# Attention's loop over batches written out on all five engines of an AdaLN block with attention and top-2 experts

## The chip, the cores and the metric

One core of a Trainium2 chip runs the whole kernel in one launch. The time is device microseconds (us) of that core; several executions are timed, and one more is profiled. The core has a tensor engine (TensorE, in the profile PE for matmuls and PEld for weight loads), VectorE (DVE), ScalarE (ACT), GpSimd (POOL) and SyncE (SP), which issues most of the DMAs. Each engine has its own program, and they meet by semaphores alone.

## What is computed

x is 8 batches of 512 tokens with 128 features. Attention has 16 heads of 64; the feed-forward part has 8 experts of 352 hidden features, of which each token uses two.

```python
mod = (_silu(L0_c) @ L0_wmod).reshape(L0_c.shape[0], 6, 1, -1)
h = _layernorm(x, axis=-1) * (1 + ca) + sa
# attention: q, k, v = h @ Wq, h @ Wk, h @ Wv
scores = jnp.einsum('bqhd,bkhd->bhqk', q, k) * SM_SCALE + bias      # T5 relative position bias
attn = jax.nn.softmax(scores, axis=-1)
out = jnp.einsum('bhqk,bkhd->bqhd', attn, v).reshape(b, s, H * DK)
x = x + ga * (out @ Wo)
h = _layernorm(x, axis=-1) * (1 + cb) + sb
# experts: for the top 2 of 8 by score, W3 (silu(W1 h) * (W2 h)), weighed by the score
x = x + gb * ffn(h)
```

## The kernel before

The program has two parts, attention and experts, one after the other. The change is in attention alone.

Heads are worked on in pairs, 8 pairs (p = 0 to 7) for each of 8 batches (b). What an engine does for one pair is written as a function slot(b, p), with one such function on each engine; a slot also holds work for the pairs before and behind it. On TensorE a slot holds, in this order: the transposes of the pair's row maxima (transpose_maxima, L885), the first part of the scores of the pair (scores_a, L909), the second part (scores_b, L921), a quarter of the weighted values of the pair before (weighted_values, L938), the scores for the row maxima of the pair behind (maxima_scores, L901), and so on in small pieces, with denominators (L952) and the projections of keys and queries of the pair after next (L874 to L876) in between. Slot 0 also holds the projection of values (L855 to L857), slot 1 the output projection of the batch before, and slot 6 the transposes of the next batch's tokens (L841).

ScalarE copies the row maxima into the query operand qb (copy_max_row, L618) and takes the exponentials (L595). VectorE adds the bias near the diagonal to the scores in PSUM (near_bias, L725), finds row maxima (L714), makes the low parts of keys and queries (L694, L701), refines inverse sums (L732), scales outputs (L741) and, in slot 4, normalises the next batch's tokens (L673). GpSimd sums the probabilities over key tiles (L542, L547) and computes a residue (L531). SyncE places the halves of keys and queries (place_pair) and loads and stores x.

The order of the slots is the same on all engines: FIRST is slots 0 and 1 of batch 0, written out. Then a loop of B - 1 = 7 passes, made by Fori on each engine by itself, with the batch in a register; a pass (ROUND) is slots 2 to 7 of batch b and slots 0 and 1 of batch b + 1. LAST is slots 2 to 7 of batch 7, written out. In LAST some work is left out, since there is no next batch. The engines' loops aren't tied together other than by the semaphores of their work.

All semaphores of the stage count up over the whole run, so a wait is for a value that depends on the batch. at() gives it:

```python
def at(b, per_batch, c):
    return (b + 1) * per_batch + c
```

With b in a register, this is register arithmetic before the wait. With b a Python number it is a constant. Addresses that depend on the batch (rstd, nmr, modT, g_attn, stats2, x and x1_dram, all by bass.ds(b, 1) or bass.ds(b * NT + t, 1)) are of the same kind. Where an instruction has several waits, some of them stand in instructions of the sequencer ahead of it.

Of the kernel before, what the change touches and what calls it, by code (L numbers as in the profile page):

```python
# [22 lines left out]
B, S, D = 8, 512, 128  # L23
# [70 lines left out]
def raw(ap):  # L94

    return ap.bitcast(F32)
# [35 lines left out]
def attention(nc, ps, x, wq, wk, wv, wo, rel_bias, cT, wmod, onehot, pick, ident, flip,  # L132
              x1_dram, line_dram, line_bf_dram, far_dram, g_attn, g_ffn, modT, stats2, eye):
    with ExitStack() as ctx:
# [136 lines left out]
        def rows(h):  # L271

            return slice(DK * h, DK * h + DK)

        def others(h):
            return slice(DK * (1 - h), DK * (1 - h) + DK)

        def at(b, per_batch, c):

            return (b + 1) * per_batch + c  # L280
# [9 lines left out]
        with nc.Block() as block:  # L290
# [164 lines left out]
            @block.sync  # L455
            def _(sp):
                def place_pair(b, p):

                    buf, c = p % 2, p % NP

                    sp.wait_ge(st_mm, at(b, 4 * NP, 4 * (p - 1))).then_inc(tiles_free, 1)
                    sp.wait_ge(k_hi_ready, at(b, NP, p + 1))
                    sp.dma_start(raw(kab[rows(0), buf, 0, :, :]),
                                 raw(k_hi[rows(0), :]).unsqueeze(1).to_broadcast([DK, 2, S])).then_inc(a0_placed, 16)
                    sp.dma_start(raw(kab[rows(1), buf, 1, :, :]),
                                 raw(k_hi[rows(1), :]).unsqueeze(1).to_broadcast([DK, 2, S])).then_inc(a1_placed, 16)
                    sp.wait_ge(k_lo_ready, at(b, NP, p + 1))
                    sp.dma_start(raw(kab[others(0), buf, 0, 0, :]), raw(k_lo[rows(0), :])).then_inc(a0_placed, 16)
                    sp.dma_start(raw(kab[others(1), buf, 1, 0, :]), raw(k_lo[rows(1), :])).then_inc(a1_placed, 16)
                    sp.wait_ge(q_hi_ready, at(b, NP, p + 1))  # L470
                    for h, placed in enumerate((a0_placed, a1_placed)):
                        sp.dma_start(raw(qa[rows(h), buf, h, :]), raw(q_hi[rows(h), :])).then_inc(placed, 16)
                        sp.dma_start(raw(qa[others(h), buf, h, :]), raw(q_hi[rows(h), :])).then_inc(placed, 16)
                    for h in range(2):
                        o = DK * (1 - h) + NT
                        sp.dma_start(raw(qb[o:o + 2 * NT, buf, h, :]), far_dram[2 * c + h]).then_inc(b_placed, 16)
                    sp.wait_ge(q_lo_ready, at(b, NP, p + 1))
                    for h in range(2):
                        sp.dma_start(raw(qb[rows(h), buf, h, :]), raw(q_lo[rows(h), :])).then_inc(b_placed, 16)

                def load_x(b):

                    sp.wait_ge(xn_ready, at(b, 1, 0))
                    sp.dma_start(x_in[:, :, :], x[bass.ds(b, 1)].rearrange("o (t p) d -> p (o t) d", p=P)
                                 ).then_inc(x_landed, 16)

                def load_residual(b):
                    sp.wait_ge(x1_ready, at(b, 1, 0))
                    sp.dma_start(x_res[:, :, :], x[bass.ds(b, 1)].rearrange("o (t p) d -> p (o t) d", p=P)
                                 ).then_inc(xr_landed, 16)  # L490

                def store_x1(b):
                    sp.wait_ge(x1_ready, at(b, 1, 1))
                    sp.dma_start(x1_dram[bass.ds(b, 1)].rearrange("o (t p) d -> p (o t) d", p=P),
                                 x_out[:, :, :]).then_inc(x1_stored, 16)

                def slot(b, p):
                    place_pair(b, p + 2)

                load_residual(0)  # L500
                place_pair(0, 0)
                load_x(1)
                place_pair(0, 1)
                for p in FIRST:
                    slot(0, p)
                with sp.Fori(0, B - 1) as b:
                    for nb, p in ROUND:
                        slot(b + nb, p)
                        if (nb, p) == (1, 1):
                            store_x1(b)  # L510
                            load_residual(b + 1)

                            following = (b + 2) % B
                            sp.wait_ge(xn_ready, at(b, 1, 2))
                            sp.dma_start(x_in[:, :, :],
                                         x[bass.ds(following, 1)].rearrange("o (t p) d -> p (o t) d", p=P)
                                         ).then_inc(x_landed, 16)
                for p in LAST:
                    if p + 2 < NP:
                        slot(B - 1, p)  # L520
                store_x1(B - 1)
                sp.wait_ge(x1_stored, at(B, 16, 0))
                sp.wait_ge(x_landed, at(B, 16, 16))

            @block.gpsimd
            def _(pool):
                def inverse_residue(b, p):

                    pool.wait_ge(inv_ready, at(b, NP, p + 1))
                    pool.wait_ge(o_ready, at(b, NP, p))  # L530
                    nc.gpsimd.tensor_tensor(residue[:, :], sums[:, :], inv_sum[:, :], ALU.mult  # L531
                                            ).then_inc(residue_ready, 1)

                def slot(b, p, outputs=True):
                    for h in range(2):
                        if h and outputs:
                            inverse_residue(b, p - 1)
                        n = 2 * p + h
                        pr = probs[:, p % 2, h]
                        pool.wait_ge(p_ready, at(b, 4 * NP, 4 * p + 2 * h + 2))  # L540
                        pool.wait_ge(keys_summed, at(b, H, n))
                        nc.gpsimd.tensor_tensor(  # L542
                            half_sum[:, :], pr[:, 0:2, :].rearrange("p t s -> p (t s)"),
                            pr[:, 2:4, :].rearrange("p t s -> p (t s)"), ALU.add).then_inc(half_ready, 1)
                        pool.wait_ge(half_ready, at(b, H, n + 1))
                        pool.wait_ge(sum_mm, at(b, NP, p))
                        nc.gpsimd.tensor_tensor(key_sum[:, h, :], half_sum[:, 0:S], half_sum[:, S:],  # L547
                                                ALU.add).then_inc(keys_summed, 1)

                for p in FIRST:  # L550
                    slot(0, p, outputs=p > 0)
                with pool.Fori(0, B - 1) as b:
                    for nb, p in ROUND:
                        slot(b + nb, p)
                for p in LAST:
                    slot(B - 1, p)
                inverse_residue(B - 1, NP - 1)

            @block.scalar
            def _(act):  # L560
# [60 lines left out]
                def slot(b, p, outputs=True, ahead=True, project=True, prior=True, following=True):  # L621
                    copy_max_row(b, p, 0)
                    copy_max_row(b, p, 1)
                    if p == 6 and project:
                        high_tokens(b + 1)
                    exponentials(b, p, 0)
                    exponentials(b, p, 1)
                    if outputs:
                        copy_sums(b, p - 1)
                    exponentials(b, p, 2)  # L630
                    if outputs:
                        log_sums(b, p - 1)
                    if project:
                        high_keys(b, p + 2)
                    if outputs:
                        inverse_sums(b, p - 1)
                    exponentials(b, p, 3)
                    if project:
                        high_queries(b, p + 2)
                    if p == 0:  # L640
                        values(b)
# [11 lines left out]
                high_queries(0, 1)  # L653
                for p in FIRST:
                    slot(0, p, outputs=p > 0, prior=False)
                with act.Fori(0, B - 1) as b:
                    for nb, p in ROUND:
                        slot(b + nb, p)
                for p in LAST:
# [6 lines left out]
            def _(dve):  # L666
# [154 lines left out]
                row_maxima(0, 0, (6, 7))  # L821
                for p in FIRST:
                    slot(0, p, outputs=p > 0, prior=False)
                with dve.Fori(0, B - 1) as b:
                    for nb, p in ROUND:
                        slot(b + nb, p)
                for p in LAST:
# [7 lines left out]
            def _(pe):  # L835
# [200 lines left out]
                maxima_scores(0, 0, (6, 7))  # L1036
                for p in FIRST:
                    slot(0, p, outputs=p > 0, prior=False)
                with pe.Fori(0, B - 1) as b:
                    for nb, p in ROUND:  # L1040
                        slot(b + nb, p)
                for p in LAST:
# [557 lines left out]
```

## Time and profile before

| what | value |
|---|---|
| median of 3 runs | 1389.09 us |
| lowest and highest | 1387.93 and 1391.8 us |
| the profiled execution's own time | 1386.12 us |
| its span, first to last instruction | 1384.2 us |
| mean granted TensorE clock, share of full | 0.936 |
| first and last L885 of attention | 81.5 and 1063.7 us |
| instruction records | 22794 |

Attention fills the time to about 1094 us, the experts the rest. A row of the timeline has the start in us, the time from the first start to the last end of a merged group, engine, line, operation, what it writes and reads, shapes and count; in brackets stands the idle time of the engine before it and what ended it. "issue" there means that the profile shows nothing that the engine waited for. Records of the sequencer (register arithmetic, waits, branches) carry a q behind the engine's name and are not counted as busy.

### The profile page before, as it was taken

The numbers are of one execution on the slowest core, as the hardware profiler recorded it, in microseconds if no ns is written. First come the engines' busy times: TensorE is split into PE (matmuls) and PEld (weight loads), VectorE is DVE, ScalarE is ACT, GpSimd is POOL, SyncE is SP. The second block draws the span as 40 slices with busy tenths as digits, with TensorE's granted clock in tenths as the row PEclk, the third lists the DMA queues.
The fourth block names the chain that finished last, engine by engine and source line by source line (L and its number), as shares of the span: only waits on it lengthen the run. The fifth ranks groups of instructions, "written<-read, shape, count | busy, mean of one in ns | idle before, by whom it ended". The sixth has DMA issues, their size and how long they took to land. (4 is left out here: it accounts for less than half of the span.)

```text
span 1384.2 us, 22794 instructions
## 1 busy us (share of the span) xinstructions
PE 1232.2 (89%) x5660; PEld 731.3 (53%) x5660; DVE 971.4 (70%) x2528; ACT 659.1 (48%) x1060; POOL 709.8 (51%) x470
## 2 busy tenths in 40 slices
PE   4889999999999999999999999999999565299992
PEld 2354446445544644464455446444644365299991
DVE  5568885887688588858876885788587455266665
ACT  3536564556455455646563554555455111144440
POOL 1026664665466456636654663657366167444441
PEclk9689999999999999999999999999999755599996
DMA  7634543545354355434543442554353341222226
GB/s 206 207 93 94 132 102 86 124 116 117 85 125 107 79 122 132 100 89 116 125 107 95 115 117 69 133 123 108 88 130 71 90 167 48 67 59 65 63 65 193
DMA packets 111937, 149.82 MB, mean 108 GB/s; under 512 B 16493, under 2 KB 56317, under 8 KB 111769
## 3 DMA queue, kind: packets, MB, share of 16 engines
q1 hardware_dynamic: 107528, 139.99, 40.9%
q0 software_dynamic: 4320, 8.92, 1.9%
q8 instruction: 24, 0.39, 0.1%
q14 instruction: 65, 0.52, 0.1%
HBM read 34.59 MB, written 14.56 MB: 36 GB/s over the span
## 5 line engine op out<-in xcount | busy, mean ns | idle before, releaser
L542 POOL TENSOR_TENSOR half_sum<-probs 128x1024 f32<-128x1024 f32 x128 | 304.0, 2375 | 340.1 <-ACT probs L595 340.1
L714 DVE CUSTOM_DVE_ANT_0 ps<-ps,bias_qk 128x512 f32<-128x512 f32 x512 | 349.8, 706 | 87.8 <-PE ps L901 87.5
L595 ACT ACTIVATE probs<-ps 128x1024 f32<-128x1024 f32 x256 | 255.5, 1021 | 96.4 <-DVE ps L725 96.3
L938 PE MATMUL ps<-probs,v_sb 128*64 128x512 f32 x1024 | 276.5, 620 | 3.9 <-DVE o_sb L741 3.9
L725 DVE TENSOR_TENSOR ps<-ps,bias_kq 128x218 f32<-128x218 f32 (+1 forms) x512 | 194.9, 436 | 98.3 <-PE ps L921 77.8
L901 PE MATMUL ps<-kab,qa 128*128 128x512 f32 x512 | 212.7, 454 | 4.1 <-DVE row_max L714 1.9
L547 POOL TENSOR_TENSOR key_sum<-half_sum 128x512 f32<-128x512 f32 x128 | 186.5, 1457 | 57.8 <-PE ps L952 44.3
L901 PEld LDWEIGHTS ps<-kab,qa 128*128 128x128 f32 x512 | 91.2, 188 | 227.0 <-issue 123.9
L909 PE MATMUL ps<-qa,kab 128*128 128x512 f32 x512 | 161.7, 417 | 19.4 <-ACT probs L595 19.4
L921 PE MATMUL ps<-qb,kab 128*128 128x512 f32 x512 | 152.8, 400 | 0.0
L531 POOL TENSOR_TENSOR residue<-sums,inv_sum 128x512 f32<-128x512 f32 x64 | 81.9, 1280 | 84.0 <-ACT inv_sum L612 84.0
L1239 POOL DMA_INDIRECT y_dram<-y_sb,rows x71 | 67.7, 954 | 93.1 <-ACT y_sb L1285 93.1
L601 ACT ACTIVATE sums<-ps 128x512 f32<-128x512 f32 x64 | 38.3, 598 | 160.3 <-PE ps L952 160.3
L909 PEld LDWEIGHTS ps<-qa,kab 128*128 128x128 f32 x512 | 87.1, 190 | 47.7 <-ACT probs L595 38.5
L921 PEld LDWEIGHTS ps<-qb,kab 128*128 128x128 f32 x512 | 92.3, 189 | 29.5 <-ACT qb L618 9.5
L618 ACT ACTIVATE qb<-ps 4x512 fp32r<-4x512 f32 x128 | 75.4, 589 | 61.2 <-PE ps L885 59.0
L938 PEld LDWEIGHTS ps<-probs,v_sb 128*64 128x64 f32 x1024 | 51.6, 135 | 90.9 <-issue 90.9
L732 DVE SCALAR_TENSOR_TENSOR residue<-residue,inv_sum 128x512 f32<-128x512 f32 x64 | 89.4, 1397 | 11.6 <-POOL residue L531 11.6
L587 ACT ACTIVATE q_hi<-ps 128x512 fp32r<-128x512 f32 x64 | 38.2, 597 | 121.1 <-PE ps L876 121.1
L1229 POOL DMA_INDIRECT rows_dram<-ext,slot_at x64 | 65.9, 1030 | 37.4 <-DVE slot_at L1377 18.2
L714 DVE DVE_READ_ACCUMULATOR2_ANT row_max<- 128x1 f32 x512 | 72.8, 142 | 0.0
L1441 DVE COPY hidT<-ps 128x384 f32<-128x384 f32 x71 | 39.6, 558 | 42.3 <-PE ps L1549 39.0
(170 smaller groups left out, 1846.1 us busy)
## 6 DMA issues: line engine op xcount, KB each, us to landing
kab<-k_hi SPq DMA_DIRECT2D x128, 256.0 KB, 3.8
qa<-q_hi SPq DMA_DIRECT2D x256, 128.0 KB, 2.4
kab<-k_lo SPq DMA_DIRECT2D x128, 128.0 KB, 3.6
qb<-q_lo SPq DMA_DIRECT2D x128, 128.0 KB
rows<-rows_dram SPq DMA_DIRECT2D x71, 65.0 KB, 1.9
y_in<-y_dram SPq DMA_DIRECT2D x8, 512.0 KB, 5.1
bias_qk<-line_bf_dram SPq DMA_DIRECT2D x1, 3584.0 KB, 14.7
w_raw<-w SPq DMA_DIRECT2D x8, 352.0 KB, 6.3
```

The source lines that it names most:

```text
L531: nc.gpsimd.tensor_tensor(residue[:, :], sums[:, :], inv_sum[:, :], ALU.mult).then_inc(residue_ready, 1)
L542: nc.gpsimd.tensor_tensor(half_sum[:, :], pr[:, 0:2, :].rearrange("p t s -> p (t s)"), pr[:, 2:4, :].rearrange("p t s -> p (t s)"), ALU.ad ...
L547: nc.gpsimd.tensor_tensor(key_sum[:, h, :], half_sum[:, 0:S], half_sum[:, S:], ALU.add).then_inc(keys_summed, 1)
L595: nc.scalar.activation(probs[:, p % 2, h, kt:kt + 2, :], ST[:, kt:kt + 2, :], ACT.Exp).then_inc(p_ready, 1)
L618: nc.scalar.activation(qb[o:o + NT, p % 2, h, :], MX[o:o + NT, 0, :], ACT.Copy).then_inc(m_placed, 1)
L714: nc.vector.tensor_tensor_reduce(out=MX[:, i % 2, :], in0=MX[:, i % 2, :], in1=bias_qk[:, (2 * p + h) % H, off:off + S], scale=1.0, scalar ...
L725: ins = nc.vector.tensor_tensor(ST[:, kt, lo:hi], ST[:, kt, lo:hi], bias_kq[:, 2 * p + h, off:off + hi - lo], ALU.add)
L732: nc.vector.scalar_tensor_tensor(out=residue[:, :], in0=residue[:, :], scalar=2.0, in1=inv_sum[:, :], op0=ALU.add, op1=ALU.mult).then_inc( ...
L901: nc.tensor.matmul(MX[:, i % 2, :], qa[:, p % 2, h, t * P:(t + 1) * P], kab[:, p % 2, h, 0, :], start=True, stop=True).then_inc(mx_mm, 1)
L909: nc.tensor.matmul(ST[:, kt, :], kab[:, p % 2, h, 0, kt * P:(kt + 1) * P], qa[:, p % 2, h, :], start=True, stop=False)
L921: ins = nc.tensor.matmul(ST[:, kt, :], kab[:, p % 2, h, 1, kt * P:(kt + 1) * P], qb[:, p % 2, h, :], start=False, stop=True)
L938: ins = nc.tensor.matmul(PV[rows(h), :], v_sb[:, kt, n * DK:(n + 1) * DK], probs[:, p % 2, h, kt, :], start=kt == 0, stop=kt == NT - 1)
```

## The change

On each of the five engines the loop made by Fori becomes a Python loop. So the seven passes are written out one after the other, b is a Python number in them, and with it all values waited for and all addresses are constants. There is no counter and no branch. Nothing else is edited: the order of slots, the tiles and the semaphores are the same.

```diff
@@ -503,7 +503,7 @@
                 place_pair(0, 1)
                 for p in FIRST:
                     slot(0, p)
-                with sp.Fori(0, B - 1) as b:
+                for b in range(B - 1):
                     for nb, p in ROUND:
                         slot(b + nb, p)
                         if (nb, p) == (1, 1):
@@ -549,7 +549,7 @@
                 for p in FIRST:
                     slot(0, p, outputs=p > 0)
-                with pool.Fori(0, B - 1) as b:
+                for b in range(B - 1):
                     for nb, p in ROUND:
                         slot(b + nb, p)
                 for p in LAST:
@@ -653,7 +653,7 @@
-                with act.Fori(0, B - 1) as b:
+                for b in range(B - 1):
@@ -821,7 +821,7 @@
-                with dve.Fori(0, B - 1) as b:
+                for b in range(B - 1):
@@ -1036,7 +1036,7 @@
-                with pe.Fori(0, B - 1) as b:
+                for b in range(B - 1):
```

## Rows read from the trace of the kernel before

**Rows 1.** The page's busy time of each engine over the whole span.
```profile
PE 1232.2 (89%) x5660; PEld 731.3 (53%) x5660; DVE 971.4 (70%) x2528; ACT 659.1 (48%) x1060; POOL 709.8 (51%) x470
```

**Rows 2.** Windows: stretch, length, busy time (x instructions) by engine, clock, DMA share, GB/s.
```profile
364.80:381.20 16.40, 13.70 (x57) 6.49 (x55) 11.42 (x29) 7.78 (x11) 8.78 (x5) 1.00 0.58 144
381.20:394.70 13.50, 13.50 (x56) 6.49 (x55) 11.59 (x29) 7.78 (x11) 8.98 (x6) 1.00 0.51 120
```

**Rows 3.** Timeline, PE: batch 0's slots 2 and 3, batch 1's slot 2 begin.
```profile
114.84 0.63 PE L885 MATMUL ps<-eye,row_max 128*68 128x128 f32 x4
...
128.41 0.63 PE L885 MATMUL ps<-eye,row_max 128*68 128x128 f32 x4
...
238.33 0.63 PE L885 MATMUL ps<-eye,row_max 128*68 128x128 f32 x4
```

**Rows 4.** Timeline, PE: batch 2's slots 2 to 7 begin, then batch 3's slot 2.
```profile
364.75 0.63 PE L885 MATMUL ps<-eye,row_max 128*68 128x128 f32 x4
...
381.17 0.63 PE L885 MATMUL ps<-eye,row_max 128*68 128x128 f32 x4
...
394.70 0.63 PE L885 MATMUL ps<-eye,row_max 128*68 128x128 f32 x4
...
408.21 0.63 PE L885 MATMUL ps<-eye,row_max 128*68 128x128 f32 x4
...
422.36 0.63 PE L885 MATMUL ps<-eye,row_max 128*68 128x128 f32 x4
...
437.04 0.63 PE L885 MATMUL ps<-eye,row_max 128*68 128x128 f32 x4
...
491.11 0.63 PE L885 MATMUL ps<-eye,row_max 128*68 128x128 f32 x4
```

**Rows 5.** Timeline, PE: batch 7's slots 2, 3, 4 and 5 begin.
```profile
996.48 0.63 PE L885 MATMUL ps<-eye,row_max 128*68 128x128 f32 x4
...
1010.11 0.63 PE L885 MATMUL ps<-eye,row_max 128*68 128x128 f32 x4
...
1023.72 0.63 PE L885 MATMUL ps<-eye,row_max 128*68 128x128 f32 x4
...
1037.35 0.63 PE L885 MATMUL ps<-eye,row_max 128*68 128x128 f32 x4
```

**Rows 6.** DVE's branch at 365.4; its waits (total, times, longest); timeline, 369 to 372.
```profile
L824 DVEq COMPARE_BRANCH  x1: 63/63/63, 365.4 to 365.4; - x1
...
DVE ps L725 <- issue: 19.4, 6, 3.3
...
369.64 1.46 DVE L725 TENSOR_TENSOR ps<-ps,bias_kq 128x218 f32<-128x218 f32 x4 [3.24 <-issue]
...
370.61 1.94 ACT L595 ACTIVATE probs<-ps 128x1024 f32<-128x1024 f32 x2 [4.00 <-DVE ps L725]
...
371.69 0.73 PE L909 MATMUL ps<-qa,kab 128*128 128x512 f32 x2 [2.55 <-ACT probs L595]
```

**Rows 7.** Timeline, ACT: copy of maxima, batch 2's slot 3 and batch 7's slot 3.
```profile
381.84 1.21 ACT L618 ACTIVATE qb<-ps 4x512 fp32r<-4x512 f32 x2 [0.97 <-PE ps L885]
...
1010.84 1.20 ACT L618 ACTIVATE qb<-ps 4x512 fp32r<-4x512 f32 x2 [1.03 <-PE ps L885]
```

**Rows 8.** Timeline, PE: its waits in batch 2's slots 5 and 6.
```profile
412.87 0.74 PE L909 MATMUL ps<-qa,kab 128*128 128x512 f32 x2 [0.48 <-ACT probs L595]
...
423.58 0.66 PE L841 MATMUL ps<-eye,xn 128*128 128x128 f32 x4 [0.59 <-DVE q_lo L701]
```

**Rows 9.** Timeline, DVE: low part of queries in batch 2 and in batch 7.
```profile
408.70 0.68 DVE L701 SCALAR_TENSOR_TENSOR q_lo<-ps,q_hi 128x512 fp32r<-128x512 f32 x1
...
1037.68 0.68 DVE L701 SCALAR_TENSOR_TENSOR q_lo<-ps,q_hi 128x512 fp32r<-128x512 f32 x1
```

**Rows 10.** DMA queues (packets, MB, share): 115 to 238; then 364.75 to 491.1, q14 alone.
```profile
q8 instruction: 4, 0.07, 0.2%
...
q14 instruction: 6, 0.05, 0.1%
```

## Prediction

> **What bounds the kernel now.** I first read the page: TensorE is busy for 89% of the span, VectorE 70%, the others about half [rows 1]. A share is a mean over stages, so the attention stage was then cut into slots. A slot is one pair of heads on all engines, and every slot begins on TensorE with the four transposes of L885, so the start of each L885 group in TensorE's timeline is a clock tick of the whole machine. Two adjacent slots of the loop, as windows: one of 13.5 us with TensorE busy in all 13.50, one of 16.4 us with 13.70 busy [rows 2]. So the stage is bound by TensorE except in single places, and the loop's edge is one.
>
> The loop runs from slot 2 of a batch to slot 1 of the next, seven passes. The first pass starts at 114.84, its second slot at 128.41, the second pass would start after its slot 1, at 238.33: its slot 2 is 13.57 long, the seven slots behind it together 109.92 [rows 3]. The third pass: slot 2 takes 364.75 to 381.17, 16.42; slots 3 and 4 13.53 and 13.51; slot 5 14.15; slot 6 14.68; slots 7, 0 and 1 together 54.07; the seven behind slot 2 are 109.94, the same as in the first pass [rows 4]. The six passes from 238.33 to 996.48 take 758.15 [rows 3, 5]; six times (13.57 + 109.93) is 741.0. So **each of six passes starts with 2.85 us more than the first pass does, 17.1 us in all**, and nothing else differs between passes.
>
> What is late there: VectorE's first L725 of the slot comes after 3.24 us of idle time put down to "issue", that is to no semaphore, and the total of such waits before L725 is 19.4 us in 6 times [rows 6]. The branch at the end of VectorE's body runs for 63 ns at 365.4, and the next work starts at 369.64 [rows 6]. ScalarE's exponentials wait 4.00 us for L725, and TensorE, which has work ahead until it needs the exponentials' bank back, then waits 2.55 us for them [rows 6]. The chain is VectorE's code, then L725, then L595, then L909.
>
> **The change part by part.** It makes no arithmetic, no tile and no order of work different. Three things change.
>
> First, the loop's counter and branch go on all five engines. VectorE's stall is at the taken branch: the first pass is entered without a taken branch, and pays nothing; the last pass's branch falls through into the written-out slots of batch 7, and slot 2 there (996.48 to 1010.11) is 13.63 long, not 16.4 [rows 5]. Six taken edges at 2.85 us are **-17.1 us**. What is late next when the stall goes is TensorE itself, as in slots 3 and 4. SyncE, GpSimd and ScalarE branch as well, in the same stretch, and all of those branches go too, so none of them can take the place of VectorE's. [...]
>
> Second, register arithmetic in front of the waits becomes constants. It would be natural to book a gain for it; the trace says otherwise, since batch 7's slots 2 to 7 and batch 0's first two are already written out. Slots 2, 3 and 4 of batch 7 do what those of the loop do, and take 13.63, 13.61 and 13.63 [rows 5], against 13.57, 13.53 and 13.51 [rows 3, 4]. **Constants make these slots 0.06 to 0.12 us longer.** The place is visible: ScalarE's copy of the row maxima (L618) follows L885's transposes by 0.97 us of idle in the loop and by 1.03 in the written-out slot [rows 7]. I read this as a wait in a different form: the instruction has two waits, and of the two the one that comes last now stands alone in front of it. TensorE's L921, released by it, has the same double wait. I take the measured 13.63, 13.61, 13.63 for slots 2, 3 and 4.
>
> For the slots of which there is no written-out copy I take bounds. Slots 7, 0 and 1 (54.07): the regular 0.09 each, as the mean of those three differences, and 0.06 more at the head of slot 1, where L885 waits for two semaphores; 0.03 of rounding, say 0.36, so 54.43. Bounds: 0 and 3 times 0.12 plus 0.12.
>
> In slots 5 and 6 TensorE waits for VectorE: 0.48 us for exponentials that are late by the normalisation L673, and 0.59 us for L701 [rows 8]. VectorE's tail of the slot gets shorter in the written-out form: L701 starts 0.49 after the slot's start in the loop (408.70 against 408.21) and 0.33 after it in batch 7 (1037.68 against 1037.35) [rows 4, 5, 9]. That is 0.16 less in each of the two places, where VectorE and not TensorE sets the time: slot 5 goes to 13.99, and slot 6 to 14.58, with 0.06 given back since its transposes L841 wait for two semaphores. The four address computations of L673 in the loop run beside the instruction before them, so nothing is booked for them.
>
> Third, the code gets longer: six more copies of the body. TensorE's queue for code (q8) moved 4 blocks in the first pass, and none in the third [rows 10]; so its body now stays on the chip and in the new kernel each pass fetches it again, about 4 or 5 blocks each time, some 30 in all. Price: the first pass did just that, and its seven slots took 109.92 against 109.94 without [rows 3, 4, 10]. Zero, then, and the cover is TensorE's own queue of work. If that cover were gone, see the last rival.
>
> **The sum.** A pass becomes 13.63 + 13.61 + 13.63 + 13.99 + 14.58 + 54.43 = 123.87 us; seven are 867.1. Before, seven take 996.48 - 114.84 = 881.6. The difference is **-14.5 us**. Against the profiled execution's own time, 1386.12 (span 1384.2 and 1.9 around it, both unchanged by the edit), that gives 1371.6. The median of the runs shown is 1389.09, 0.2% above the profiled one, and the runs scatter over 3.9 us; the new kernel will be timed by a median too, so I add the same offset: **1374.6 us**.
>
> **The rivals.**
>
> A. The longer waits hit everywhere and VectorE's tail does not help: slots 5 and 6 get 0.12 each instead of -0.16 and -0.10, and every other slot 0.12, with twice 0.06 for the double waits of L841 and L885. A pass is 123.49 + 8 times 0.12 + 0.12 = 124.57, seven 872.0: -9.6 us, 1379.5. For it: the tax is measured in three slots, in all of them positive. Against: L701's earlier start is measured as well.
>
> B. No tax outside slots 2 to 4 and more relief: slot 1 contains a wait of TensorE for VectorE too, whose size in the written-out form no row shows; at twice the 0.16 for it, a pass is 123.49 - 0.16 - 0.16 - 0.32 = 122.85, seven 860.0: -21.7 us, 1367.4. Against: the tax sits at the head of every slot.
>
> C. The branch costs what a branch instruction costs, and the stall is of the place, not of the edge: whoever reads slot 2's code first waits. Then only 6 times 0.063 goes, the tax stays, and the time is within 0.3% of before, 1388.7 to 1391. Against it are both slots 2 without the stall, 13.57 and 13.63 [rows 3, 5]. [...]
>
> D. Slower: **code fetch of TensorE becomes exposed.** At present its loop body is fetched once. Some 30 more blocks are crossed; at 0.48 us exposed for each the gain is gone (14.5 / 30), and at 0.62 us each the kernel is 4.2 us slower. If a crossing cost TensorE what VectorE's edge costs, 2.85 us, it would be 30 times 2.85 = 85 us less the 14.5: 1460 us. For it: TensorE is the bound and has no slack in 13.50 of 13.5 us. Against it: the first pass and batch 7's slots, which cross such borders with no slot longer than its sisters. [...]
>
> **How the numbers follow.** Forecast 0.62; A 0.17; B 0.12; C 0.05; D 0.04. Forecast, A and B are faster by more than 0.3%, which is 4.2 us and about what a measurement of this kernel can tell from no change: 0.91. C is the same: 0.05. D is slower: 0.04. The range spans A and B, which hold the bounds of the unknown slots, and about 1 us for the scatter of medians: 1366.5 to 1381.
>
> **What would show it.** In the new profile the L885 ticks should be regular: no slot 2 above 13.7, and no "issue" wait before L725 (19.4 us before). Slots 3 and 4 of all batches should be near 13.6, not 13.5; slot 5 below 14.1. TensorE's code queue should move about 50 blocks instead of 24. The ALU and register records before the waits should be gone, with no gain from them in TensorE-bound slots. I am wrong if slot 2 keeps a stall in any batch (C), if TensorE shows waits of "issue" at irregular slots (D), or if slots 7, 0, 1 differ by more than 0.2 us each from 13.5, 19.4 and 21.2.

## The result and the profile after

Medians: 1388.51 us before (4 runs, 1387.67 to 1391.8) and 1366.86 us after (4 runs, 1365.41 to 1370.47); the ratio is 0.9844 with a 95% interval of 0.9819 to 0.9869. The forecast was 1374.6 us in a range of 1366.5 to 1381: faster, inside the range, near its low end. The profiled executions have spans of 1384.2 and 1364.7 us, 19.5 us apart.

First the ticks of the machine, as in [rows 3 to 5]. Timeline of the kernel after, PE: start of the loop's part (slot 2 of batch 0), then slots 2 to 7 of batch 2, slots 0, 1 and 2 of batch 3, and slot 2 of batch 7.

```profile
114.33 0.63 PE L885 MATMUL ps<-eye,row_max 128*68 128x128 f32 x4
...
360.82 0.63 PE L885 MATMUL ps<-eye,row_max 128*68 128x128 f32 x4
...
374.42 0.63 PE L885 MATMUL ps<-eye,row_max 128*68 128x128 f32 x4
388.02 0.63 PE L885 MATMUL ps<-eye,row_max 128*68 128x128 f32 x4
401.62 0.63 PE L885 MATMUL ps<-eye,row_max 128*68 128x128 f32 x4
415.56 0.63 PE L885 MATMUL ps<-eye,row_max 128*68 128x128 f32 x4
430.20 0.63 PE L885 MATMUL ps<-eye,row_max 128*68 128x128 f32 x4
443.80 0.63 PE L885 MATMUL ps<-eye,row_max 128*68 128x128 f32 x4
463.26 0.60 PE L885 MATMUL ps<-eye,row_max 128*68 128x128 f32 x4
484.08 0.63 PE L885 MATMUL ps<-eye,row_max 128*68 128x128 f32 x4
...
977.15 0.63 PE L885 MATMUL ps<-eye,row_max 128*68 128x128 f32 x4
```

Slot 2 is 13.60 long where it was 16.42 [rows 4]. Slots 3, 4 and 7 are 13.60 (13.5 before), slot 5 13.94 (14.15), slot 6 14.64 (14.68), slot 0 19.46 and slot 1 20.82. The seven passes take 977.15 - 114.33 = 862.8 us against 881.6 [rows 3, 5]: 18.8 of the 19.5 us are here. What precedes them is 0.5 shorter, what follows 0.2; in the experiments whose edits leave these two parts as they were, they still move by 4.3 us before the passes (111.3 to 115.6) and 5.5 us behind them (384.2 to 389.7), which is why cases below are compared by their seven passes, and totals only by medians.

VectorE's "issue" wait before L725 (19.4 us in 6 times, [rows 6]) is not in the list any more. ScalarE's L618 has the longer idle in every slot, as batch 7 had in [rows 7]. TensorE's two waits for late work [rows 8] are shorter. A wait of VectorE between 115 and 977 us (total, times, longest), then timeline rows of ScalarE in slot 3 and of TensorE in slots 5 and 6 of batch 2, then the page's DMA queues for code:

```profile
DVE ps L725 <- PE ps L921: 68.8, 49, 6.4
...
375.14 1.20 ACT L618 ACTIVATE qb<-ps 4x512 fp32r<-4x512 f32 x2 [1.03 <-PE ps L885]
...
406.07 0.74 PE L909 MATMUL ps<-qa,kab 128*128 128x512 f32 x2 [0.16 <-ACT probs L595]
...
416.71 0.63 PE L841 MATMUL ps<-eye,xn 128*128 128x128 f32 x4 [0.52 <-DVE q_lo L701]
...
q8 instruction: 49, 0.80, 0.2%
q14 instruction: 59, 0.48, 0.1%
```

TensorE's queue for code (q8) moved 49 blocks instead of 24, and no slot of a pass is longer than the same slot of another pass by more than 0.06 us.

Where the forecast was off is slot 1. It holds a chain of steps one behind the other on VectorE: the gate L748 on the output projection, the residual L755, the statistics L759, then L725, and behind it the row maxima L714. TensorE waits for these maxima in the two L901 behind them, since L901 writes the banks that L714 reads. First the kernel before in slot 1 of batch 3, then the kernel after, timelines of VectorE and of TensorE:

```profile
481.52 0.69 DVE L748 TENSOR_TENSOR x_out<-ps,g_attn 128x512 f32<-128x512 f32 x1 [6.03 <-PE ps L961]
482.34 0.69 DVE L755 TENSOR_TENSOR x_out<-x_out,x_res 128x512 f32<-128x512 f32 x1
483.19 0.87 DVE L759 BATCH_NORM_STATS2 stats<-x_out 128x128 f32 x4 [0.16 <-DVE x_out L755]
483.98 0.76 DVE L725 TENSOR_TENSOR ps<-ps,bias_kq 128x218 f32<-128x218 f32 x2
...
485.45 1.14 PE L901 MATMUL ps<-kab,qa 128*128 128x512 f32 x2
```

```profile
474.71 0.69 DVE L748 TENSOR_TENSOR x_out<-ps,g_attn 128x512 f32<-128x512 f32 x1 [5.79 <-PE ps L961]
475.43 0.69 DVE L755 TENSOR_TENSOR x_out<-x_out,x_res 128x512 f32<-128x512 f32 x1
476.16 0.87 DVE L759 BATCH_NORM_STATS2 stats<-x_out 128x6 f32<-128x128 f32 x4
476.95 0.76 DVE L725 TENSOR_TENSOR ps<-ps,bias_kq 128x218 f32<-128x218 f32 x2
...
478.72 0.85 PE L901 MATMUL ps<-kab,qa 128*128 128x512 f32 x2
```

From L748 to L725 it was 2.46 us and is 2.24, and L748 itself starts 0.04 us after the end of the projection L961 instead of 0.25. Up to these two L901 TensorE's row of work lies at the same places in the slot to 0.04 us. They end 16.70 us into the slot in the kernel before and 16.31 after, and there the slot gets shorter, from 21.22 to 20.82. In this chain the register arithmetic isn't hidden.

### The profile page after: what moved, and what is told of

Same layout as the page of the kernel before. It is cut to its first block and busy times, and to the rows that moved or that the text cites. A ratio compares the mean times of both kernels' runs of the same rounds, so it can differ in the third digit from the quotient of the medians.

```text
span 1364.7 us, 20262 instructions
## 1 busy us (share of the span) xinstructions
PE 1232.0 (90%) x5660; PEld 730.8 (54%) x5660; DVE 963.4 (71%) x2528; ACT 658.9 (48%) x1060; POOL 709.4 (52%) x470
## 5 line engine op out<-in xcount | busy, mean ns | idle before, releaser
L542 POOL TENSOR_TENSOR half_sum<-probs 128x1024 f32<-128x1024 f32 x128 | 304.1, 2376 | 329.7 <-ACT probs L595 329.7
L714 DVE CUSTOM_DVE_ANT_0 ps<-ps,bias_qk 128x512 f32<-128x512 f32 x512 | 349.8, 706 | 90.8 <-PE ps L901 90.4
L725 DVE TENSOR_TENSOR ps<-ps,bias_kq 128x218 f32<-128x218 f32 (+1 forms) x512 | 195.0, 436 | 86.9 <-PE ps L921 85.8
L901 PE MATMUL ps<-kab,qa 128*128 128x512 f32 x512 | 213.7, 456 | 2.3 <-DVE row_max L714 2.1
L901 PEld LDWEIGHTS ps<-kab,qa 128*128 128x128 f32 x512 | 91.3, 188 | 226.7 <-DVE row_max L714 109.4
L921 PE MATMUL ps<-qb,kab 128*128 128x512 f32 x512 | 154.7, 404 | 0.0
L531 POOL TENSOR_TENSOR residue<-sums,inv_sum 128x512 f32<-128x512 f32 x64 | 81.9, 1279 | 79.1 <-ACT inv_sum L612 79.1
L921 PEld LDWEIGHTS ps<-qb,kab 128*128 128x128 f32 x512 | 92.4, 189 | 34.6 <-issue 17.1
L618 ACT ACTIVATE qb<-ps 4x512 fp32r<-4x512 f32 x128 | 75.2, 587 | 65.0 <-PE ps L885 63.3
L732 DVE SCALAR_TENSOR_TENSOR residue<-residue,inv_sum 128x512 f32<-128x512 f32 x64 | 81.5, 1273 | 11.5 <-POOL residue L531 11.5
L714 DVE DVE_READ_ACCUMULATOR2_ANT row_max<- 128x1 f32 x512 | 72.6, 142 | 0.0
```

The source lines that it names most:

```text
L542: nc.gpsimd.tensor_tensor(half_sum[:, :], pr[:, 0:2, :].rearrange("p t s -> p (t s)"), pr[:, 2:4, :].rearrange("p t s -> p (t s)"), ALU.ad ...
L714: nc.vector.tensor_tensor_reduce(out=MX[:, i % 2, :], in0=MX[:, i % 2, :], in1=bias_qk[:, (2 * p + h) % H, off:off + S], scale=1.0, scalar ...
L725: ins = nc.vector.tensor_tensor(ST[:, kt, lo:hi], ST[:, kt, lo:hi], bias_kq[:, 2 * p + h, off:off + hi - lo], ALU.add)
L901: nc.tensor.matmul(MX[:, i % 2, :], qa[:, p % 2, h, t * P:(t + 1) * P], kab[:, p % 2, h, 0, :], start=True, stop=True).then_inc(mx_mm, 1)
L921: ins = nc.tensor.matmul(ST[:, kt, :], kab[:, p % 2, h, 1, kt * P:(kt + 1) * P], qb[:, p % 2, h, :], start=False, stop=True)
```

## The experiments

The slots of each kernel, as means over the loop's passes from the L885 ticks, in us; the first column names the engines that are written out, and "passes" is from slot 2 of batch 0 to slot 2 of batch 7:

| kernel | slot 2 | 3 | 5 | 6 | 0 | 1 | passes |
|---|---|---|---|---|---|---|---|
| before | 16.4 (13.57 in the first) | 13.52 | 14.13 | 14.70 | 19.35 | 21.23 | 881.6 |
| after | 13.61 | 13.60 | 13.93 | 14.63 | 19.47 | 20.81 | 862.8 |
| VectorE alone written out | 13.58 | 13.49 | 14.15 | 14.75 | 19.35 | 20.78 | 861.8 |
| all but VectorE | 16.2 (13.62 in the first, 17.86 once) | 13.58 | 13.92 | 14.60 | 19.46 | 21.26 | 882.6 |
| VectorE, GpSimd and SyncE | 13.57 | 13.50 | 14.15 | 14.75 | 19.38 | 20.79 | 862.1 |
| VectorE and ScalarE | 13.55 | 13.56 | 13.89 | 14.58 | 19.35 | 20.79 | 859.8 |
| all, two waits swapped | 13.51 | 13.49 | 13.91 | 14.63 | 19.38 | 20.71 | 858.3 |
| all, four waits swapped | 13.51 | 13.50 | 13.87 | 14.59 | 19.28 | 20.73 | 857.4 |

**Whose edge is it?** Two kernels divide the change between the engines. The first:

```diff
-                with dve.Fori(0, B - 1) as b:
+                for b in range(B - 1):
```

> Only VectorE's loop is written out; the other four engines keep Fori. Theory (VectorE's taken branch alone makes the edge, and the longer waits come from ScalarE's and TensorE's constants): slot 2 of every batch 13.5 to 13.6, slots 3, 4 and 7 at 13.5 as in the kernel before, slot 1 at 20.8 as with everything written out, a pass 122.8 us, seven 860, against 881.6 before and 862.8 with all written out: about 22 us faster than before, 3 us faster than all written out. Rival (each engine's edge costs, the next latest one takes over): slot 2 stays at 14.5 or more, gain under 16 us.

Measured: 1364.73 us median, ratio to before 0.9834 (0.981 to 0.9859). Slot 2 is 13.58 and nothing takes the edge's place although four engines still branch; slots 3 and 7 stay at 13.49 and 13.50, slot 1 is 20.78. What I had not expected: slots 5 and 6 aren't relieved (below), and so a pass is 123.1 and not 122.8. The second kernel has the same edit on sp, pool, act and pe, and none on dve.

> All loops written out but VectorE's. Theory: slot 2 keeps its 2.8 us in six of seven passes (16.4 to 16.5 against 13.6), slots 3, 4 and 7 are 13.6 (longer waits on ScalarE and TensorE), slot 1 stays at 21.2 to 21.4 since VectorE's register work stays; seven passes take 885 to 888 us, 4 to 6 us more than before. Rival (edges of several engines share the 17 us): slot 2 below 15.9 and seven passes under 880.

Measured: one run of 1386.12 us; the passes take 882.6 us. The edge is all there, on VectorE. Timeline of VectorE at slot 2 of batch 2, and the ticks around it:

```profile
371.35 0.78 DVE L725 TENSOR_TENSOR ps<-ps,bias_kq 128x218 f32<-128x218 f32 x2 [3.22 <-issue]
...
366.48 0.63 PE L885 MATMUL ps<-eye,row_max 128*68 128x128 f32 x4
382.73 0.63 PE L885 MATMUL ps<-eye,row_max 128*68 128x128 f32 x4
396.31 0.63 PE L885 MATMUL ps<-eye,row_max 128*68 128x128 f32 x4
```

3.22 us of idle, against 3.24 in [rows 6]; slot 2 16.25, slot 3 13.58. Five of the six edges cost 2.6 us here, and one 4.2. So VectorE's loop costs the 17 us and slot 1's 0.4 us a pass; the other four loops cost nothing at their edges. I had expected 885 to 888 and had 882.6: slots 5 and 6 were shorter than forecast.

**Branch or fetch?** If any taken branch on VectorE cost 3 us, a short loop would too.

```diff
-                    for t in range(NT):
+                    with dve.Fori(0, NT) as t:
                         nc.vector.bn_stats(stats2[:, bass.ds(b * NT + t, 1), :].rearrange("p o s -> p (o s)"),
-                                           x_out[:, t, :])
+                                           x_out[:, bass.ds(t, 1), :].rearrange("p o d -> p (o d)"))
```

> Everything written out, but the four statistics of VectorE in slot 1 (L759) become a loop of four turns with a body of one instruction, 3 taken branches on VectorE's critical chain in each of seven passes. Theory (the stall of an edge is the fetch of code that is no longer on the chip, not the branch): each taken branch costs 0.1 to 0.4 us, slot 1 goes from 20.81 to between 21.1 and 22.0. Rival (any taken branch on VectorE stalls some 3 us): slot 1 at 29 us or more, 60 us in all.

Measured: one run of 1373.33 us, slot 1 at 22.08 instead of 20.81, passes 872.8. Timeline of VectorE:

```profile
476.47 0.29 DVE L759 BATCH_NORM_STATS2 stats<-x_out  x1 [0.34 <-DVE x_out L755]
476.98 0.30 DVE L759 BATCH_NORM_STATS2 stats<-x_out  x1 [0.22 <-issue]
477.50 0.29 DVE L759 BATCH_NORM_STATS2 stats<-x_out  x1 [0.22 <-issue]
478.00 0.29 DVE L759 BATCH_NORM_STATS2 stats<-x_out  x1 [0.21 <-issue]
```

Each turn is 0.52 us where the four in a row of the kernel after span 0.87, 0.22 each: a taken branch with its register work costs 0.3 us here, a tenth of the edge's stall of 3.24. The edge's price is then not the branch but what it jumps to.

The queues for code tell what that is. Queue q14 in the kernel before, in two windows of 0.25 us behind the branch of 365.4 (366.25 to 366.50 and 367.50 to 367.75), then in the same pass of the kernel with VectorE alone written out (357.98 to 481.08):

```profile
q14 instruction: 1, 0.01, 7.7%
q14 instruction: 1, 0.01, 8.7%
...
q14 instruction: 3, 0.02, 0.1%
```

From the branch (365.4) to the L725 of 369.64 the queues for code move two blocks, these two, and nothing else. All seven passes with VectorE's loop move 42 blocks on q14 and the third one 6 [rows 10]; with VectorE alone written out it is 21 and 3. More blocks move on q14 also when other engines are written out: over the whole run 43 with VectorE alone, 51 with ScalarE as well and 51 with GpSimd and SyncE as well; so it is not VectorE's queue alone, and the 3 more in a pass are put down to VectorE because its loop is the one difference. In the kernel with VectorE alone written out the other four branch, ahead of the third pass, at 355.3 (TensorE), 356.9 (ScalarE), 357.7 (GpSimd) and 363.9 (SyncE). From 324.5 to 379.4 q14 moves nothing there, and TensorE's q8 one block, between 356.0 and 356.5; slot 2 is 13.59 all the same. Ahead of the second pass (branches from 232.2 to 241.1) q14 does move two blocks, at 236.2 and 238.6, and slot 2 is 13.55. The short loop has no block on q14 in its turns (474 to 479). So I read VectorE's stall as a fetch of its code, and the edges of the other four are free.

The next kernel has VectorE's first pass written out and then a loop of three turns with two batches in each, so two taken edges are left, with twice the code in between.

```diff
-                with dve.Fori(0, B - 1) as b:
-                    for nb, p in ROUND:
-                        slot(b + nb, p)
+                for nb, p in ROUND:
+                    slot(nb, p)
+                with dve.Fori(0, 3) as b2:
+                    for half in range(2):
+                        for nb, p in ROUND:
+                            slot(b2 * 2 + 1 + half + nb, p)
```

> Only VectorE differs from the kernel before: its first pass is written out, and then a loop of three turns has two batches in its body. So two taken edges are left of six, and twice as much code lies between an edge and its target. Theory (a fixed price for each taken edge): slot 2 is 16.4 in two batches of six (3 and 5) and 13.6 in the other four; seven passes 881.6 - 4 x 2.85 = 870. Rival (the price grows with the length of the body, as all of it is fetched again): two edges with 5 us or more, seven passes 874 or more.

Measured: one run of 1372.82 us, passes 870.8; slot 2 is long in batches 3 and 5 alone. But it is 17.33 there, 3.75 us too much and not 2.85. That the sum came out at the expected 870 is luck: the two edges cost 1.8 us more than expected, and the other slots gave 1.4 us back, 1.0 of them in slot 1. VectorE's stall is no longer than before (2.63 us of "issue", with a block of code in it from 483.25 to 483.50), so its price doesn't grow with the body. The extra is TensorE's clock, which the windows of slot 2 of batch 3 show (stretch, length, busy times, granted clock, DMA share, GB/s):

```profile
484.50:488.80 4.30, 2.15 (x11) 1.20 (x9) 2.92 (x9) 1.94 (x2) 0.35 (x1) 1.00 0.79 201
488.80:491.80 3.00, 3.00 (x8) 1.20 (x8) 1.42 (x5) 1.02 (x2) 2.83 (x2) 0.50 0.26 78
```

TensorE is idle for 2.15 of 4.3 us at full clock, and then has 0.50 of it for 3.0 us of work: the four matmuls of the denominators (L952, here L955) span 1.98 us there and 1.08 at 376.77 in batch 2, which with the others beside them is an estimated 1 us or more of loss. At the other edge the clock was 0.56 from 737.5 to 741.0. The same happened once in the kernel with all but VectorE written out, in its slot of 17.86 (clock 0.54 for 3.5 us). In the six edges of the kernel before it didn't happen (its clock is 1.00 from 98 to 1076), though TensorE's idle there was longer (2.53 to 2.63 us).

**Does TensorE's code fetch show?** In the kernel written out its code streams, 49 blocks, and the slots of all passes are alike within 0.06 us. To see the price of a fetch that isn't hidden, TensorE alone kept a loop, with two batches in its body, in the same form as the diff just shown; all the others were written out.

> All written out but TensorE, whose first pass is written out and whose loop then has three turns of two batches. Its body for one batch stayed on the chip (no code fetched on its queue in a pass of the kernel before, 4 blocks of 16 KB and more in the first); a body of two is about 10 blocks, over 160 KB. Theory (TensorE pays at an edge too, as soon as its body doesn't stay on the chip): its code queue moves blocks all through the stage as in the kernel written out, and at the two taken edges (slot 2 of batches 3 and 5) TensorE stalls; as its sequencer branches 2.4 us ahead of its work, of 3 to 4 us some 1 to 2 are exposed, slot 2 is 14.5 to 15.5 there and 13.55 elsewhere. Rival (TensorE's fetch never shows): all slots 2 alike within 0.1 us.

Measured: one run of 1373.52 us, passes 866.5. The code queue moved 56 blocks, and two slots are longer than their sisters at the edge: slot 1 of batches 3 and 5, 23.26 and 24.00 against 20.8 (its end, not slot 2, since the first instruction behind the branch is L885). Timeline of TensorE, its waits (total, times, longest), and the page's line of the queue:

```profile
483.45 1.08 PE L938 MATMUL ps<-probs,v_sb 128*64 128x512 f32 x4
486.94 0.62 PE L885 MATMUL ps<-eye,row_max 128*68 128x128 f32 x4 [2.41 <-issue]
...
PE ps L885 <- issue: 5.5, 2, 3.1
...
q8 instruction: 56, 0.92, 0.3%
```

So TensorE has the same weakness, 2.4 and 3.1 us at an edge, as soon as its body has two batches; with a body of one batch it pays nothing: at the taken edges of the four kernels here that have it, slot 2 is 13.55 to 13.61 (but for VectorE's own two), and in the kernel before TensorE has no wait of "issue". The stall is more than the 1 to 2 us that I had expected: the work queued ahead of the branch didn't cover as much of it. TensorE's queue for code moves a block between 484.25 and 484.50, as the first stall begins, and one between 733.50 and 733.75, within the second. Over the seven passes it moves 5 blocks in the kernel before, 30 in the kernel written out and 36 here. 30 blocks of 16 KB are 4.3 a pass, so a batch is an estimated 70 KB of code, whose loop needs no fetch in the third pass [rows 10], and two are 140 KB, whose loop has blocks moving in each pass. Nor do the 30 blocks crossed in straight code show in any slot of the kernel written out.

**What makes constants slower?** L618 and L921 have two waits each. In the trace of the kernel written out the second in the code has a record of its own: 128 records of 17 ns on ScalarE under L616, as many as there are L618, and 64 of 51 ns on TensorE under L917. The lines of the first waits, L615 and L916, have none. With the order changed the counts are the same under the same two lines, so the wait that stands second in the code is apart there too. In both pairs the second was the wait that ends last: L885 ends L618's idle (1.03 us), and in the kernel before L618 ends that of L921's weight loads (9.5 us in 49 times). Two pairs were swapped in the kernel written out:

```diff
-                    act.wait_ge(b_placed, at(b, 64 * NP, 64 * (p + 1)))
                     act.wait_ge(max_t_mm, at(b, NP, p + 1))
+                    act.wait_ge(b_placed, at(b, 64 * NP, 64 * (p + 1)))
...
-                        pe.wait_ge(b_placed, at(b, 64 * NP, 64 * (p + 1)))
                         pe.wait_ge(m_placed, at(b, H, 2 * p + 1))
+                        pe.wait_ge(b_placed, at(b, 64 * NP, 64 * (p + 1)))
```

> Everything written out, and in two places the order of two waits is swapped in the code, so that the one that comes last in time stands on the instruction itself: ScalarE's copy of the row maxima (L618) has the transposes' semaphore there, TensorE's second scores (L921) the copy's. Theory (the 0.09 us per slot is the hand-over through a separate wait instruction): slots 2, 3, 4 and 7 go from 13.60 to 13.50, L618's idle from 1.03 to 0.97 us, a pass from 123.26 to about 122.5, seven passes from 862.8 to 857.5, 5 us faster than all written out. Rival (it is the constants themselves, or fetch of code): no slot changes, 862.8.

Measured: 1361.11 us median, ratio to before 0.9802 (0.9777 to 0.9827), passes 858.3 against 862.8. Ticks of slots 2, 3 and 4 of batch 2 and the copy of the maxima:

```profile
357.98 0.63 PE L885 MATMUL ps<-eye,row_max 128*68 128x128 f32 x4
371.46 0.63 PE L885 MATMUL ps<-eye,row_max 128*68 128x128 f32 x4
384.95 0.63 PE L885 MATMUL ps<-eye,row_max 128*68 128x128 f32 x4
...
372.12 1.20 ACT L618 ACTIVATE qb<-ps 4x512 fp32r<-4x512 f32 x2 [0.97 <-PE ps L885]
```

The idle is back at 0.97, the slots at 13.48 and 13.49. In the medians the gain is not clear of noise, as the intervals of the two ratios overlap (0.9777 to 0.9827 and 0.9819 to 0.9869); in the slots it is, 0.10 to 0.11 us in slots 2, 3, 4 and 7. Two more pairs on TensorE, in L841 (q_lo first) and in L885 of slot 1 (v_copied first), were swapped as well:

> The two swaps of before, and two more on TensorE: in the transposes of the next batch's tokens (L841) the wait for q_lo stands first, and in the transposes of row maxima of slot 1 (L885) the wait for v_copied. Theory: slot 6 goes from 14.63 to 14.57, and the end of slot 0 from 19.38 to 19.32; seven passes 857.5 against 858.3, so some 5 us less than with everything written out and no swap (862.8), and under 1 us less than with two swaps, which is below what the timing can tell. Rival: these two waits aren't the last ones, or other waits stand behind, and nothing moves: 858.3.

Measured: 1361.15 us median (5 runs, 1355.51 to 1362.86), ratio 0.9798 (0.9766 to 0.983), passes 857.4. Slot 0 went from 19.38 to 19.28 in every pass, as the swap in L885 should make it. Slot 6 went from 14.63 to 14.59, but slot 5, in which nothing was swapped, moved by as much (13.91 to 13.87), so that the swap in L841 helped is not shown. In the median it can't be told from the kernel with two swaps. These two have the lowest medians of those that do all of the work.

**Whose relief is it in slots 5 and 6?** I had put it to VectorE, and VectorE alone didn't bring it. Two more divisions:

> VectorE, GpSimd and SyncE written out, ScalarE and TensorE in their loops. Slots 5 and 6 were 14.15 and 14.7 with VectorE alone written out, and 13.9 and 14.6 with the other four. Theory (the relief in slots 5 and 6 is ScalarE's: its copy L583 stands behind four waits whose register work is exposed, and L612, L531, L542, L732 and L701 follow it in a chain): slot 5 stays at 14.1 to 14.15 and slot 6 at 14.7, slot 3 at 13.5, a pass 123.0 to 123.2. Rival (GpSimd's own register work between L531 and L542): slot 5 at 13.9 to 14.0.

Measured: one run of 1363.74 us, slot 5 at 14.15, slot 6 at 14.75.

> VectorE and ScalarE written out, GpSimd, SyncE and TensorE in their loops. Theory (relief in slots 5 and 6 by ScalarE): slot 5 at 13.9 to 14.0, slot 6 at 14.6; of the longer wait, ScalarE's half of 0.06 us at L618 is there and TensorE's is not, so slots 3 and 4 come out at 13.53 to 13.57; slot 2 at 13.6, no edge. Rival: slot 5 at 14.15, as with VectorE alone.

Measured: one run of 1362.82 us, slot 5 at 13.89, slot 6 at 14.58, slots 3 and 4 at 13.56. The relief is ScalarE's. Its copy L583 stands behind four waits; first the kernel with VectorE, GpSimd and SyncE written out and ScalarE in its loop (slot 5 begins at 398.53), then the one with VectorE and ScalarE written out (401.90), timelines of ScalarE, GpSimd and VectorE:

```profile
393.73 0.60 ACT L583 ACTIVATE k_hi<-ps 128x512 fp32r<-128x512 f32 x1 [0.16 <-PE ps L876]
...
396.17 2.39 POOL L542 TENSOR_TENSOR half_sum<-probs 128x1024 f32<-128x1024 f32 x1
...
397.70 1.40 DVE L732 SCALAR_TENSOR_TENSOR residue<-residue,inv_sum 128x512 f32<-128x512 f32 x1
399.02 0.68 DVE L701 SCALAR_TENSOR_TENSOR q_lo<-ps,q_hi 128x512 fp32r<-128x512 f32 x1
```

```profile
396.95 0.60 ACT L583 ACTIVATE k_hi<-ps 128x512 fp32r<-128x512 f32 x1
...
399.38 2.37 POOL L542 TENSOR_TENSOR half_sum<-probs 128x1024 f32<-128x1024 f32 x1
...
401.06 1.23 DVE L732 SCALAR_TENSOR_TENSOR residue<-residue,inv_sum 128x512 f32<-128x512 f32 x1
402.21 0.68 DVE L701 SCALAR_TENSOR_TENSOR q_lo<-ps,q_hi 128x512 fp32r<-128x512 f32 x1
```

L583 starts 4.80 us ahead of the slot in the first and 4.95 in the second, L732 0.83 and 0.84, but L732 lasts 1.40 and 1.23, and so L701 comes at 0.49 and 0.31. What shortens an instruction on VectorE when ScalarE is early? GpSimd's half_sum (L542) stands between them: it follows L531, which follows ScalarE's L612, and ends at 398.56 in the first and 401.75 in the second, 0.03 us behind the slot's start and 0.15 ahead of it. L732 ends 0.54 us behind L542 in both. If L732 is held until GpSimd is done, a shorter L542 should free it. Both tests leave out keys from the denominators. The first halves L542, in the kernel written out:

```diff
                         nc.gpsimd.tensor_tensor(
-                            half_sum[:, :], pr[:, 0:2, :].rearrange("p t s -> p (t s)"),
-                            pr[:, 2:4, :].rearrange("p t s -> p (t s)"), ALU.add).then_inc(half_ready, 1)
+                            half_sum[:, 0:S], pr[:, 0, :], pr[:, 2, :], ALU.add).then_inc(half_ready, 1)
...
-                        nc.gpsimd.tensor_tensor(key_sum[:, h, :], half_sum[:, 0:S], half_sum[:, S:],
+                        nc.gpsimd.tensor_tensor(key_sum[:, h, :], half_sum[:, 0:S], half_sum[:, 0:S],
```

> Everything written out; GpSimd's L542 adds 512 instead of 1024 columns (half of the keys is left out of the denominators), so it ends about 1.2 us sooner. Theory (VectorE's L732, which reads two tensors of SBUF, is held until GpSimd's L542 has ended): L732 takes 0.7 to 0.8 us instead of 1.26 to 1.4 in the slots' tail, L701 starts 0.4 us or more sooner, and slots 5 and 6 get shorter by 0.2 to 0.4 us each (13.93 to about 13.6, 14.63 to about 14.3). Rival (L732 is slow by itself, 1.2 us, and starts late for another reason): its mean stays over 1.1 us and slots 5 and 6 stay.

Measured: one run of 1360.85 us, slots 5 and 6 at 13.94 and 14.66, L732 (here L731) at 1.28 us: nothing moved. But GpSimd's next sum had moved up behind L542, and GpSimd was done 0.13 us ahead of the next slot, exactly as before. It is no verdict. The second test makes L542 128 columns wide, with the following sum spreading them:

```diff
-                            half_sum[:, :], pr[:, 0:2, :].rearrange("p t s -> p (t s)"),
-                            pr[:, 2:4, :].rearrange("p t s -> p (t s)"), ALU.add).then_inc(half_ready, 1)
+                            half_sum[:, 0:P], pr[:, 0, 0:P], pr[:, 2, 0:P], ALU.add).then_inc(half_ready, 1)
...
-                        nc.gpsimd.tensor_tensor(key_sum[:, h, :], half_sum[:, 0:S], half_sum[:, S:],
-                                                ALU.add).then_inc(keys_summed, 1)
+                        part = half_sum[:, 0:P].unsqueeze(1).to_broadcast([P, NT, P])
+                        nc.gpsimd.tensor_tensor(key_sum[:, h, :].rearrange("p (t d) -> p t d", d=P), part, part,
+                                                ALU.add).then_inc(keys_summed, 1)
```

> Everything written out; GpSimd's L542 adds 128 instead of 1024 columns, and L547 spreads these over its 512 (most keys are left out of the denominators). With L542 halved only, L547 had moved up behind it, and GpSimd was done at the same moment as before (0.13 us ahead of the next slot), so that case couldn't tell. Now both are done about 1.0 us ahead of the next slot, before VectorE's L732 starts (0.83 ahead). Theory (L732 is held until GpSimd is done): L732 takes 0.7 to 0.8 us instead of 1.27, L701 starts at -0.2 us instead of 0.35, slot 5 goes from 13.93 to 13.6 and slot 6 from 14.63 to about 14.2. Rival (L732 is slow by itself): 1.2 us and more, slots 5 and 6 at 13.9 and 14.6.

Measured: one run of 1359.57 us; slot 5 is 13.62 and slot 6 14.08. The group of L732 (busy, mean ns), first in the kernel after, then here:

```profile
L732 DVE SCALAR_TENSOR_TENSOR residue<-residue,inv_sum 128x512 f32<-128x512 f32 x64 | 81.5, 1273 | 11.5 <-POOL residue L531 11.5
```

```profile
L732 DVE SCALAR_TENSOR_TENSOR residue<-residue,inv_sum 128x512 f32<-128x512 f32 x64 | 44.1, 690 | 11.9 <-POOL residue L531 11.9
```

690 ns against 1273: L732 is held by GpSimd. Nothing of GpSimd overlaps it here, and in a pass of the kernel after each of its L732 ends 0.54 to 0.56 us behind the end of the L542 that it began beside. The expectation was met in slot 5 (13.6) and in slot 6 nearly (14.08 against 14.2).

## Why the prediction was right, and where it was off

*The edge.* Forecast -17.1 us, from the second to seventh pass. Slot 2 lost its stall in all six places, and the two kernels that divide the engines show that it was VectorE's; the two blocks of code moved within the stall speak for a fetch. The branch's own record of 63 ns [rows 6] says nothing of the edge. That nothing would take its place was argued from all branches going; the kernel with VectorE alone shows more, that the other branches cost nothing in any pass (slot 2 at 13.55 to 13.59).

*The longer waits.* Forecast 0.06 to 0.12 us in each TensorE-bound slot, from the written-out slots of batch 7. Measured: 13.60 against 13.52 in slot 3, and the two swaps gave back 4.5 us over the seven passes. Its cause, the last wait standing apart, was argued then and is shown now. Slot 0 took 0.12 of the 0.15 us that slot 0 and the head of slot 1 were given.

*Slots 5 and 6.* Forecast 13.99 and 14.58, measured 13.93 and 14.63. The sizes held, since they were read from batch 7; the owner was wrong. It isn't VectorE's register work but ScalarE's ahead of L583, handed on through GpSimd's L542, for whose end VectorE's L732 is held.

*Slots 7, 0, 1: the term that was mis-sized.* Forecast 54.43 together, measured 13.60, 19.47 and 20.81, in all 53.89. All of the 0.54 us is slot 1, which I had given the tax alone, because TensorE's row of work in it looked full; seven times 0.54 is 3.8 of the 4.3 us by which the passes (867.1 forecast, 862.8 measured) came out shorter. The relief stood in rival B at twice 0.16 us, and slot 1 got 0.41 shorter. The prediction named it as a sign of being wrong if slot 7, 0 or 1 was off 13.5, 19.4 or 21.2 by more than 0.2 us: slot 1 was, by 0.4. The step that failed is reading one engine's stretch as bound by it without looking at the chain of dependent steps on VectorE inside, whose gaps of 0.13 and 0.16 us (482.34 against the end of L748 at 482.21, and L759's idle) stood in the trace of before.

*Code fetch on TensorE.* Forecast zero, measured zero, with 25 blocks more. Rival D's exposed fetch was seen on TensorE, but at a taken edge (2.4 and 3.1 us) and not in straight code.

*The rest.* Of the medians' 21.7 us the seven passes explain 18.8; the remaining 2.9 are not explained by the edit, and the parts around the passes vary by more than that from kernel to kernel. The passes alone would have given 1370.3 (1389.09 - 18.8), in the middle between the forecast and the end of the range; the median of 1366.86 is only 0.4 us inside it. It lies 0.5 us from rival B's 1367.4, and that is chance: B has no longer waits outside slots 2 to 4, and slots 7 and 0 took 0.11 and 0.12 us.

## What to carry to other kernels

In this kernel TensorE's loop was free at its edge with a body of one batch and stalled 2.4 and 3.1 us with two; VectorE's stalled 3.2 us already with one; ScalarE's, GpSimd's and SyncE's were free. Blocks of code moved at the stalls. Look for idle of "issue" just behind the branch and for blocks on the queues for code in the same place, ask which engine's loop they belong to, and write out that one alone. Register arithmetic before waits cost nothing where another engine was the bound, and 0.4 us a pass in slot 1's chain of dependent steps. Where an instruction has several waits, put first in the code the one that ends last: in this kernel that was worth a quarter of what the unrolling gave in the passes (4.5 of 18.8 us).

## What the runs showed of the hardware

- A taken branch on VectorE in a loop with one instruction in its body costs about 0.3 us a turn with its register work (a turn is 0.52 us against 0.22); with a body of one batch (460 records from branch to branch) it has 3.2 us of idle behind it, in which queue q14 moves two blocks of code.
- TensorE's own loop is free at its edge with a body of one batch, and stalls 2.4 and 3.1 us with two.
- When the wait that ends last stands in an instruction of its own ahead of the one that needs it, ScalarE's copy starts 0.06 us later than with that wait on the instruction: 1.03 against 0.97 us.
- After idles of 2.15, 2.10 and 2.50 us TensorE ran 3.0 to 3.5 us at a granted clock of 0.50 to 0.56 of full, in both edges of one kernel and one of another. The six edges of the kernel before, with idles of 2.53 to 2.63 us, and the two of TensorE's own loop, with 2.4 and 3.1, didn't lower it (1.00 behind them). What decides stays open.
- VectorE's L732 takes 0.69 us alone and 1.27 on average beside GpSimd, and then ends some 0.55 us behind GpSimd's L542.
